# A fused transformer kernel: the router's parts at other places in the attention's steps, and w1 loaded during the attention

## What was changed

Every router part of the attention gets a new place in the steps. On TensorE the turned rows, the logits, the next batch's xn and the ranks all stand behind the step's last `turn`, at p = 2 to 7. The ranks, best two, masks and counts of batch b-1 are made in batch b instead of b+1. The scatters are spread over steps 0 to 5, and those of batch 6 stand at the end of GpSimd's attention queue. w1 is loaded one expert a batch, at p = 2, into a buffer that lives through both stages; its room comes from xn, which now shares the buffer of the router's turned rows. The split of w1 in the router stage stands in pieces between the last batch's router steps.

```diff
-        xr = sb("xn", [P, NT, D])
+        xr = rt.xT[:].rearrange("p c n -> p (c n)").rearrange("p (t e) -> p t e", t=NT)
 # SyncE, attention
+                        if p == 2:
+                            sp.dma_start(rt.w1_lo[:, b, :, :].bitcast(F32),
+                                         d["w1"][b].rearrange("(c p) n -> p c n", p=P)).then_inc(rt.w1_in, 16)
 # TensorE, attention
                             pe.wait_ge(q_lo, s + 1)
-                            if p + 1 == PAIRS:
-                                pe.wait_ge(xn_lo, DC * (b + 2))
                             if p == 0 and r2:
-                                pe.wait_ge(rt.step, RS * (b - 2) + 1)
-                            if p == 2 and r2:
                                 pe.wait_ge(rt.step, RS * (b - 2) + 12)
+                            if p in (3, 4) and r1:
+                                pe.wait_ge(rt.copied, DC * (b - 1) + p - 2)
                             if p == 5 and r1:
-                                pe.wait_ge(rt.copied, DC * b)
+                                pe.wait_ge(rt.step, RS * (b - 1) + 1)
+                            if p in (6, 7) and not last:
+                                pe.wait_ge(xn_lo, DC * (b + 1) + p - 5)
...
                         if old:
                             weigh_v(b1, p1, s - 1)
-                        if p == 1 and r2:
-                            ranks(b - 2, s)
+                        scores(s, p, 3)
+                        turn(n + 1, 1)
+                        if p in (2, 3) and r1:
+                            turn_rows(b - 1, 1 - w, p - 2, s)
                         if p == 4 and r1:
-                            turn_rows(b - 1, 1 - w, 0, s)
-                        if p == 6 and not last:
-                            pe.wait_ge(q_lo, s + 2)
-                            turn_xn(b + 1, 0, jp[:])
-                        if p == 7 and r1 and not last:
                             if b == 1:
                                 pe.wait_ge(rt.gw_in, 16)
                             make_logits(b - 1, s)
-
-                        scores(s, p, 3)
-                        turn(n + 1, 1)
-                        if p == 4 and r1:
-                            turn_rows(b - 1, 1 - w, 1, s)
-                        if p == 6 and not last:
-                            pe.wait_ge(xn_lo, DC * (b + 1) + 1)
-                            turn_xn(b + 1, 1, jp[:])
+                        if p in (5, 6) and not last:
+                            pe.wait_ge(q_lo, s + 2)
+                            turn_xn(b + 1, p - 5, jp[:])
+                        if p == 7 and r1:
+                            ranks(b - 1, min(s, NSTEP - 2))
 # VectorE, attention (cut)
+                        if p in (5, 6) and not last:
+                            xn_low(b + 1, p - 5, 1 - w, jp[:])
+                        if p == 4 and r1:
                             row.take_logits(b - 1, jp[:, 0:NT * NE])
+                        if p == 7 and r1:
+                            row.places(b - 1, jp[:, 0:NT * NE])
                         if old:
                             add_out(b if p >= 1 else b - 1, s - 1, 0)
+                        if p == 1 and r1:
+                            row.aggregate(b - 1)
+                        if p == 3 and not last:
+                            mean_and_var(b + 1)
+                        if p == 5 and r1:
+                            row.best_two(b - 1)
+                        if p == 6 and r1:
+                            row.count(b - 1)
...
                     copy_turned(NP - 1, 3, s % 2, s)
+                    row.slots(B - 2)
                     add_out(B - 1, s - 1, 1)
 # GpSimd, attention
+                def after():
+                    divide(NP - 1, 3)
+                    send.first(B - 2, range(NT))
+                    send.shift(B - 2)
+                    send.second(B - 2, range(NT))
 # router stage
-                for e in range(NE):
-                    sp.dma_start(w1_raw[:, e, :, :], d["w1"][e].rearrange("(c p) n -> p c n", p=P)).then_inc(ro.w1_in, 16)
-                send.first(L - 1, range(NT))
-                send.shift(L - 1)
-                send.second(L - 1, range(NT))
...
-                    if e == 1:
+                    if e == 4:
                         copy_rows_T()
...
                 row.statistics(L)
                 row.aggregate(L)
+                weights_lo(range(1))
                 row.normalize(L)
+                weights_lo(range(1, 6))
                 row.take_logits(L, lp[L % 2][:])
                 row.best_two(L)
+                row.masks(L)
                 row.count(L)
+                weights_lo(range(6, 7))
                 row.places(L, rp[L % 2][:])
                 row.slots(L)
-                weights_lo(range(NE))
+                weights_lo(range(7, NE))
```

More of the change, by code:

```diff
@@ L1480, in body @@
                             load_v(b + 1, 0)
-                batches(sp, before, body, lambda: None)
+                batches(sp, before, body, lambda: sp.wait_ge(rt.w1_in, 16 * NE))
             @block.tensor
@@ L1548, in turn_rows @@
                         pe.wait_ge(rt.normed, r + 1)
-                        pe.wait_ge(q_lo, s + 2)
-                    else:
-                        pe.wait_ge(rt.copied, DC * r + 1)
+                    pe.wait_ge(q_lo, s + 2)
                     for t in range(NT):
@@ L1657, in copy_rows_T @@
                     act.wait_ge(rt.turned, DC * r + c + 1)
-                    if c == 0 and not (isinstance(r, int) and r == 0):
-                        act.wait_ge(rt.logits, r)
+                    if c == 0:
+                        act.wait_ge(xn_turned, DC * (r + 2))
                     act.activation(rt.xT[:, c, :], jp[:], ACT.Copy).then_inc(rt.copied, 1)
@@ L1711, in body @@
                             copy_o(s - 1)
[L1712 to L1715, removed]
                         exponents(n + 3, 3)
                         copy_turned(n + 1, 1, u, s)
[L1718 to L1721, removed]
+                        if p in (2, 3) and r1:
+                            copy_rows_T(b - 1, p - 2)
+                        if p in (5, 6) and not last:
+                            xn_high(b + 1, p - 5, 1 - w, jp[:])
                 def after():
@@ L1790, in normalize @@
                             dve.wait_ge(xn_turned, DC * b)
+                        if b >= 2:
+                            dve.wait_ge(rt.logits, b - 1)
                     for t in ts:
@@ L1824, in body @@
                         if p == 0 and r2:
[L1825 to L1836, removed]
+                            row.slots(b - 2)
+                        if p == 1 and r1:
+                            row.statistics(b - 1)
+                        if p == 2 and r1:
                             row.normalize(b - 1)
-                        if p == 4 and not last:
+                        if p == 3 and not last:
                             token_stats(b + 1, range(NT))
-                            mean_and_var(b + 1)
                         if p == 5 and not last:
                             normalize(b + 1, range(NT))
+                        if p == 6 and r1:
+                            row.masks(b - 1)
                         invert(n + 1, 1)
@@ L1846, in body @@
                             q_low(s + 1, 1 - u)
-                        if p == 6 and not last:
-                            xn_low(b + 1, 0, 1 - w, jp[:])
                         row_max(n + 3, 3)
@@ L1915, in body @@
                             send.constants(p - 2)
-                        if p == 3 and r1:
+                        divide(n, 0)
+                        if p == 2 and r1:
                             send.inverse_deviation(b - 1)
                             send.renumber(b - 1)
[L1919 to L1924, removed]
+                        if p == 1 and r2:
+                            send.first(b - 2, (1,))
+                        if p == 3 and r2:
                             send.shift(b - 2)
-                        if r2 and p in (6, 7):
-                            send.second(b - 2, (2 * (p - 6), 2 * (p - 6) + 1))
+                        if p in (4, 5) and r2:
+                            send.second(b - 2, (2 * p - 7,))
                         if not (last and p == PAIRS - 1):
@@ L1930, in body @@
                         divide(n + 1, 1)
+                        if p in (0, 1, 2) and r2:
+                            send.first(b - 2, ((0, 2, 3)[p],))
+                        if p in (3, 4) and r2:
+                            send.second(b - 2, (2 * p - 6,))
+                        if p == 4 and not last:
+                            inverse_deviation(b + 1)
                         divide(n + 2, 2)
@@ L1933, in body @@
                             k_high(s + 2, u)
-                batches(pool, before, body, lambda: divide(NP - 1, 3))
+                def after():
[3 more added lines that the diff above has]
```

(45 more changed lines are left out.)

## The program it belongs to

```python
# attention: 16 heads of 64, context of 512 tokens
scores = einsum('bhid,bhjd->bhij', qh, k) * SCALE
attn = softmax(scores, axis=-1)
x = x + tanh(g_xattn[1]) * einsum('bte,de->btd', out, W0)

# experts: 8 experts, top 2, D_FF 512, on xn = layernorm(x)
router_logits = einsum('bsd,de->bse', xn, gate_w)
top_logits, top_idx = top_k(router_logits, 2)
top_w = softmax(top_logits)
h = silu(einsum('bsd,edf->ebsf', xn, w1))
y = einsum('ebsf,efd->ebsd', h, w2)
x = x + tanh(g_ffn[1]) * einsum('ebsd,bse->bsd', y, combine)
```

## Where the time went without the edit

| what | value |
|---|---|
| median of 3 runs | 1922.37 us |
| profiled execution's own time | 1920.85 us |
| its span | 1919.0 us |
| mean granted TensorE clock | 0.933 |
| busy, PE / DVE / ACT / POOL | 85% / 66% / 50% / 47% |
| PE busy, 470 to 1425 us (attention) | 897.93 of 955 us |
| PE busy, 1540 to 1600 us (router stage) | 14.63 of 60 us |
| router stage, first issue to the experts' first load | 1545.48 to 1592.67 us |

### Its profile

One profiled execution on the slowest core, in us unless ns is written; L12 is line 12 of the kernel. 1 busy time (PEld: TensorE's weight loads), 2 busy tenths in 40 slices (PEclk: granted clock), 3 DMA queues, 4 the chain that ended last, 5 costly groups with the idle time before them and its releaser, 6 DMA issues. The chain is left out here.

```text
span 1919.0 us, 33533 instructions
## 1 busy us (share of the span) xinstructions
PE 1637.5 (85%) x10234; PEld 1304.9 (68%) x10251; DVE 1260.0 (66%) x2844; ACT 951.2 (50%) x2068; POOL 911.1 (47%) x1048
## 2 busy tenths in 40 slices
PE   5576639999969999999999999999999927999990
PEld 3366627777757777777777777777777725888880
DVE  5556846767657787777787877778778753434435
ACT  2244336666556666666666566666566621222220
POOL 2023254343346665566676666666666632222220
PEclk9787769999989999999999999999999967999995
DMA  6255124444342222222222122222221062222218
GB/s 233 85 128 105 50 99 152 163 148 169 140 160 81 58 72 72 72 84 61 75 83 86 54 92 80 78 67 77 83 81 61 29 214 82 69 71 68 69 60 265
DMA packets 115904, 190.83 MB, mean 99 GB/s; under 512 B 13312, under 2 KB 57472, under 8 KB 113472
## 3 DMA queue, kind: packets, MB, share of 16 engines
q1 hardware_dynamic: 104496, 167.29, 28.0%
q0 software_dynamic: 6480, 17.74, 2.5%
q10 hardware_dynamic: 4800, 4.20, 0.7%
HBM read 130.22 MB, written 58.89 MB: 99 GB/s over the span
## 5 line engine op out<-in xcount | busy, mean ns | idle before, releaser
L1878 POOL TENSOR_SCALAR xnT<-xnT,at_inverse_sums 128x512 f32<-128x512 f32 x512 | 349.0, 697 | 330.5 <-DVE at_inverse_sums L1747 323.6
L1519 PE MATMUL at_turned<-ident,xnT 128*128 128x128 f32 x2048 | 271.5, 275 | 10.3 <-POOL xnT L1878 10.0
L1519 PEld LDWEIGHTS at_turned<-ident,xnT 128*128 128x128 f32 x2048 | 241.6, 142 | 51.2 <-POOL xnT L1878 16.9
L1674 ACT ACTIVATE xnT<-at_scores_b,at_neg_max 128x512 f32<-128x512 f32 x256 | 176.7, 690 | 182.5 <-DVE at_neg_max L1753 180.8
L1753 DVE TENSOR_REDUCE at_neg_max<-at_scores_b 128x1 f32<-128x512 f32 x256 | 174.7, 682 | 44.0 <-PE at_scores_b L1511 43.1
L1674 ACT ACTIVATE xnT<-at_scores_a,at_neg_max 128x512 f32<-128x512 f32 x256 | 175.4, 685 | 0.5
L1753 DVE TENSOR_REDUCE at_neg_max<-at_scores_a 128x1 f32<-128x512 f32 x256 | 174.1, 680 | 1.0 <-PE at_scores_a L1511 1.0
L2379 POOL DMA_INDIRECT expert_result<-ex_y,ex_result_numbers x71 | 68.2, 961 | 217.1 <-DVE ex_result_numbers L2485 161.4
L1892 POOL TENSOR_TENSOR at_k_lo_twice<-at_k_raw,at_k_hi_twice 128x512 fp32r<-128x512 f32 x128 | 161.5, 1287 | 2.0 <-POOL rt_rows L2101 1.3
L2460 ACT ACTIVATE ex_hidden<-ex_h_psum 128x512 f32<-128x512 f32 x71 | 42.4, 597 | 206.6 <-PE ex_h_psum L2410 206.6
L1510 PE MATMUL at_scores_b<-at_k_hi_twice,at_q_stack 128*128 128x512 f32 x256 | 137.4, 537 | 2.7 <-DVE at_q_stack L1740 2.7
(11 more groups left out here) (304 smaller groups left out, 3793.7 us busy)
## 6 DMA issues: line engine op xcount, KB each, us to landing
at_k_raw<-k_rows SPq DMA_DIRECT2D x256, 128.0 KB
v_rows<-bn_v_out SPq DMA_DIRECT2D x32, 512.0 KB, 2.8
k_rows<-bn_k_out SPq DMA_DIRECT2D x32, 512.0 KB, 2.9
at_w_q<-wq_halves SPq DMA_DIRECT2D x64, 256.0 KB, 2.9
at_v<-v_rows SPq DMA_DIRECT2D x16, 1024.0 KB, 4.8
ex_rows<-expert_in SPq DMA_DIRECT2D x72, 128.5 KB, 2.1
gate_raw_weights<-M_rows SPq DMA_DIRECT2D x16, 512.0 KB, 6.5
x_res<-in_x SPq DMA_DIRECT2D x8, 512.0 KB, 5.0
```

Of the source, the lines that this page charges most:

```text
L1519: last = pe.transpose(tp[hd][:, j, :], pr[:, m, hd, j * P:(j + 1) * P], k.ident[:])
L1674: act.activation(pr[:, m, hd, :], bank[:], ACT.Exp, bias=nmax[:, m, hd:hd + 1], accum_out=sums[:, m, hd:hd + 1]).then_inc(exped, 1)
L1878: pool.tensor_scalar(pr[:, m, hd, :], pr[:, m, hd, :], rinv[:, m, hd:hd + 1], 1.0, ALU.mult, ALU.mult).then_inc(normed, 1)
```

## On the chip

New time over old: 0.9825, so faster.

The kernel after takes 1891.34 us in the median of 4 runs (1888.37 to 1891.61), beside 1923.97 us for the kernel before; the ratio is 0.9825, interval 0.9805 to 0.9846. The medians lie 32.6 us apart. The predicted time was 1893 us. The profiled execution took 1891.61 us, its span is 1889.8 us, 29.2 us less than before, and its mean granted clock 0.935.

A forecast was written before the change was run, and what follows sets the result against it. The prediction took TensorE to set the attention's pace, busy 898 of 955 us. It summed -26.8 + 2.5 - 8 to -32 us, gave 3 us back for new waits, and forecast 1893 us, range 1880 to 1911.

The forecast's parts named there:

- these parts wait because they stand in mid-step: Attention, TensorE: router parts in the middle of a step wait for VectorE's read of bank "proj", some 2 us each time.
- 26.8 us for these waits: Attention, TensorE: waits of 13.5 us ahead of the ranks and 13.3 us ahead of the turned rows go almost whole.
- +2.5 for batch 6's logits and ranks: Attention: batch 6's logits and ranks now fall here, about 2.5 us more of TensorE.
- +3 for new waits: 3 us given back, since VectorE now waits at ends of steps for logits, ranks and the halves of xn.
- 8 us predicted: Tail: net gain of 8 us, from w1 being there already and quicker scatters, less the cost of batch 6's scatters.
- w1's early load: Tail: the last batch's logits no longer wait for w1; its first scatter falls near 1563 instead of 1570.9.
- that costs 4 us: Tail: batch 6's eight scatters in GpSimd's queue delay the router stage's beginning from 1545.5 to 1549.4, costing 4 us.
- 4 us more: Tail: the last batch's four scatters, no longer beside the w1 split, take 0.96 instead of 1.97 us each; 4 us gained.
- The other side: Attention: VectorE's end-of-step waits hold up row maxima and TensorE, 50 us, time 1940; slower was given 0.04.

## Review

### Why the time came out as predicted, and where the sum did not

**The main cause.** The kernel went from 1923.97 to 1891.34 us, and 26.1 of the 29.2 us between the two traces were gained in the attention, where TensorE sets the pace and had been idle for the router's sake. TensorE had waited 13.5 us ahead of the ranks and 13.3 us ahead of the turned rows for VectorE to read the shared PSUM bank. Both waits are gone. Moving nothing but the ranks behind the step's last transposes, in the kernel before, made the attention 13.6 us and the kernel 10.6 us shorter; putting rows and ranks back into mid-step, in the kernel after, made the attention 19.3 us longer.

**What the prediction had at nothing: the clock.** About 8 of the 26.1 us came through TensorE's granted clock. In the attention before it fell five times to 0.50 (1.2 GHz), each time within 0.7 us of the end of a wait of 2.2 us, and the step then took 1.5 to 1.6 us more. In the attention after it never fell. With rows and ranks back in mid-step it fell twice, again some 1 us after such a wait. With only the ranks moved in the kernel before it fell twice instead of five times, and some 4.6 of the 13.6 us were that. The waits are not its only occasion: with VectorE's work moved instead, it fell three times, twice of them after the logits' small products. What makes it fall was not tested by itself, and these counts are of one trace of each kernel.

**The step "these parts wait because they stand in mid-step" was half of the mechanism.** (A step is named by p, 0 to 7, the pair of heads in its batch.) They wait because, in that same step, VectorE does some 2 us of router work ahead of its read of the bank. Where it has none, a part in mid-step waits for almost nothing: put back to mid-step at p = 7, the ranks waited 0.8 us in all over seven batches. And with only VectorE's work moved behind the read, in the kernel before, 2.0 of the 26.8 us were left, with TensorE's queue untouched. Either side could be moved. VectorE's side gave 17.2 us in time, and 13.6 us in the attention of its trace, as part of it came back in the steps that took up the moved work.

**The term "26.8 us for these waits" went as forecast, but it was not worth 26.8 us, and the attention's sum was too small.** I had it at -26.8, +2.5 for batch 6's logits and ranks, +3 for new waits, -21.3 in all; measured were -26.1. Besides the clock, two terms were off. I left out the 10.0 us that TensorE waited for divides behind paired scatters, which fell to 0.6 us; with the scatters in pairs again the attention was 12.6 us longer. And the new waits were larger: those ahead of the q projection rose from 8.3 to 18.2 us, 9.9 us. They stand in the steps right behind the turned rows and the halves of xn, where ScalarE and VectorE must first have emptied the bank. The ledger of waits is 13.5 + 13.3 + 1.0 + 9.4 - 9.9 = 27.3 us; less 2 us for batch 6's logits (1.85 us on TensorE in each batch) and ranks that leaves 25.3, near the measured 26.1. That closeness is in part luck. The ledger holds none of the clock's 8 us, and a wait taken out gives less time than it lasted: with the ranks alone moved, each of six waits of 2.2 us made its step 1.5 us shorter. At the same clock the steps gave about 18 us, 3 less than my sum.

**The tail: 8 us predicted, 2.7 measured.** The gain of w1's early load was sized well. Batch 7's first scatter goes out 17.3 us after the stage's beginning instead of 25.5, and with w1 loaded and split in the stage again the tail was 11.5 us longer. The step that failed is the cost of batch 6's scatters in GpSimd's attention queue, "that costs 4 us". The router stage begins 8.1 us after the last residual add instead of 0.3, which is 7.8 us where I had 4: the last scatter ends 3.2 us after that add, and 4.9 us more pass before the stage's first work. I had counted the scatters but not what follows the last one. With the renumbering and the four second-choice scatters moved into the router stage, where GpSimd is idle, the tail shrank by 8.2 us and the time was 1886.81 us. A second, smaller error: "4 us more" for the scatters of batch 7's first choices. The four took 6.05 us instead of 8.5, and their landing held GpSimd 4.63 us instead of 1.6 while the padding rows were written at the same time; the two about cancel. Of the stage's 10.5 us (47.2 to 36.7), 8.2 lie ahead of the first scatter, and 2.3 at its end, where the experts' first load came 3.5 us after the last scatter instead of 5.8.

**The other side did not come.** I had priced waits of VectorE at the ends of steps at up to 50 us on TensorE. VectorE did wait there, 6.7 us for the logits alone, but the row maxima of the next step came in time: TensorE shows no wait for them, and 0.6 us for divides.

So the forecast of 1893 us met 1891.34 by luck as well: its main mechanism is shown, but the attention came out 4.8 us better than its sum, through the clock, and the tail 5.3 us worse, and the two errors cancel.

**The scatters and the split.** A scatter takes GpSimd 0.96 us by itself, the first of a group up to 1.12. While VectorE runs the subtraction that splits w1, it takes up to 1.97 us: so in the kernel before, with w1 back in the router stage, and with batch 6's second choices there. The Trainium skill, page "GPSIMD Engine Reference", section 1 "Specifications", says that GpSimd shares its SBUF interfaces with VectorE, with contention when a VectorE instruction has two SBUF inputs. The subtraction has two, and by that rule the traces agree, with 1.97 us beside it and 0.96 without; that this is the cause was not tested by itself.

### What to carry to other kernels

When a small product waits for a shared PSUM bank, look at what the bank's reader does in its own queue just ahead of the read; move that, or move the product behind the read, and put nothing else where the next owner of the bank needs it at once. Price a wait by the change of its step, not by its length, and look at the granted clock behind it: a wait of 2.2 us was worth 1.5 us here, or 3 us where the clock fell after it. Spread side work over steps by what each queue has free in that step, as the same pair of scatters cost nothing in one step and 2.2 us in another. Before work is put at the end of a stage's queue, add what passes between its last DMA issue and the next stage, and ask if the engine is idle in the stage behind.

### What the runs showed of the hardware

Where GpSimd's attention queue ended with a scatter, the router stage began 4.9 us after it: 1522.6 to 1527.49 in the kernel after, where ScalarE's first work is at 1527.52, and 1523.3 to 1528.18 with w1 back in the router stage. In the kernel with batch 6's renumbering and second-choice scatters moved into the router stage it was 4.6 us (1517.8 to 1522.35), which the last add at 1521.7 may have set. It is no fixed price of a stage's end: at the end of the router stage of the kernel after, where GpSimd waits until its scatters have landed, the experts' first load came 3.5 us after the last scatter (1560.7 to 1564.20). What the 4.9 us are was not tested.

The granted clock was 0.50 in the router stage of the kernel after, 1527 to 1564 us, with TensorE busy 5.8 of 37 us; that is the lower of its two levels, 1.2 GHz. The 16 small products of the last batch's logits took 3.58 us there, and 1.85 us in the attention, where the granted clock was 1.00.
